# A routing phase whose shared expert runs two sequences behind the routing

### Which function is being tuned?

```python
logits = (flat @ gate_W.T).astype(jnp.float32)
probs = jax.nn.softmax(logits, axis=-1)
top_v, top_i = jax.lax.top_k(probs, K)            # K = 2 of 8 experts
gates = jnp.zeros((T, e), probs.dtype).at[jnp.arange(T)[:, None], top_i].set(top_v)
...
gs = jax.nn.silu(jnp.einsum('bsd,ndf->nbsf', hidden_states, w1_s))
us = jnp.einsum('bsd,ndf->nbsf', hidden_states, w3_s)
shared = jnp.einsum('nbsf,nfd->bsd', gs * us, w2_s) / w1_s.shape[0]
return alpha * shared + (1.0 - alpha) * routed
...
x = x + 0.5 * _L1_ffn_ref(_layernorm(x, axis=-1), ...)
```

### What was edited?

The shared expert's products for a sequence move two bodies (LATE = 2) behind its routing, so the phase has 22 bodies where it had 20; the transposed activations get four buffers instead of one. VectorE fills the block table inside body 17, behind the slots of the last sequence and before the last two hidden tiles. All eight pads are issued on SP's queue. In the core of the diff, `live(b)` is true for 0 <= b < 16:

```diff
+LATE = 2
...
-        rt = Route(ph, c, 1, ROWS_DEEP)
+        rt = Route(ph, c, 1, ROWS_DEEP, 2 + LATE)
...
-        bodies = range(SEQS + 4)
+        bodies = range(SEQS + 4 + LATE)
...
-            blocks_of.pad(nc, sp, mybir.EngineType.SP, t, range(0, EXPERTS, 2))
+            blocks_of.pad(nc, sp, mybir.EngineType.SP, t, range(EXPERTS))
...
-                if live(i - 2):
-                    middle(i - 2)
+                if live(i - 2 - LATE):
+                    middle(i - 2 - LATE)
                 f.combine(nc, dve, i, i % DEEP)
-                if live(i - 3):
-                    add_shared(i - 3)
+                if live(i - 3 - LATE):
+                    add_shared(i - 3 - LATE)
                 for part in range(rt.choice_parts):
                     rt.choices(nc, dve, i - 1, (i - 1) % ROWS_DEEP, logit_ps, part)
                     rt.take_slots(nc, dve, i - 2, (i - 2) % ROWS_DEEP, count_ps, part)
-            dve.wait_ge(rt.slots.sem, rt.slots.after(SEQS - 1))
-            blocks_of.fill(nc, dve)
+                if i == SEQS + 1:
+                    dve.wait_ge(rt.slots.sem, rt.slots.after(SEQS - 1))
+                    blocks_of.fill(nc, dve)
...
+                if live(i - 1) and i - 1 >= rt.turned:
+                    act.wait_ge(s_up.sem, s_up.after(i - 1 - rt.turned))
                 rt.take_hT(nc, act, i - 1, hT_ps)
                 rt.double(nc, act, i - 1, (i - 1) % ROWS_DEEP)
-                if live(i - 1):
-                    act.wait_ge(s_up.sem, s_up.after(i - 1, 1))
-                    if i >= 2:
-                        act.wait_ge(s_hid.sem, s_hid.after(i - 2))
+                b = i - 1 - LATE
+                if live(b):
+                    act.wait_ge(s_up.sem, s_up.after(b, 1))
+                    if b >= 1:
+                        act.wait_ge(s_hid.sem, s_hid.after(b - 1))
                     nc.scalar.activation(sg[:, :, :], up_ps[0], ACT.Silu).then_inc(s_silu.sem, 1)
                 rt.gate_exp(nc, act, i - 1, (i - 1) % ROWS_DEEP)
-            blocks_of.pad(nc, act, mybir.EngineType.Activation, t, range(1, EXPERTS, 2))
...
                     rt.transpose(nc, pe, b, b % ROWS_DEEP, hT_ps)
                     rt.logits(nc, pe, b, logit_ps)
+                b = i - 1 - LATE
+                if live(b):
                     if b >= 1:
                         pe.wait_ge(s_hid.sem, s_hid.after(b - 1))
                     for w in range(2):
                         for m in range(CHUNKS):
                             ins = nc.tensor.matmul(up_ps[w][:, m, :], c.w[:, at + w * FF + m * P:at + w * FF + (m + 1) * P],
-                                                   rt.hT[:, :], start=True, stop=True)
+                                                   rt.hT[:, b % rt.turned, :], start=True, stop=True)
                         ins.then_inc(s_up.sem, 1)
-                b = i - 2
+                b = i - 2 - LATE
                 if live(b):
                     pe.wait_ge(s_hid.sem, s_hid.after(b))
```

More of the change, by code:

```diff
@@ L454, with __init__ @@
 class Route:
-    def __init__(self, ph, c, layer, deep=DEEP):
-        self.c, self.layer, self.k = c, layer, layer + 1
+    def __init__(self, ph, c, layer, deep=DEEP, turned=1):
+        self.c, self.layer, self.k, self.turned = c, layer, layer + 1, turned
         E = EXPERTS
@@ L463, in __init__ @@
         self.rs = ph.sb("r_rs", [P, 2, 2])
-        self.hT = ph.sb("hT", [P, 2 * P])
+        self.hT = ph.sb("hT", [P, turned, 2 * P])
         self.l, self.u = ph.sb("l", [P, 2, E]), ph.sb("u", [P, 2, E])
@@ L561, in take_hT @@
         if self.layer:
-            ins = nc.scalar.activation(self.hT[:, :], bank[:, 0:2 * P], ACT.Copy)
+            ins = nc.scalar.activation(self.hT[:, b % self.turned, :], bank[:, 0:2 * P], ACT.Copy)
         else:
-            ins = nc.scalar.activation(self.hT[:, :], bank[:, 0:2 * P], ACT.Identity, bias=self.c.col[:, B2:B2 + 1],
+            ins = nc.scalar.activation(self.hT[:, b % self.turned, :], bank[:, 0:2 * P], ACT.Identity, bias=self.c.col[:, B2:B2 + 1],
                                        scale=self.c.col[:, G2:G2 + 1])
@@ L570, in logits @@
         for t in range(2):
-            ins = nc.tensor.matmul(bank[:, t * EXPERTS:(t + 1) * EXPERTS], self.hT[:, t * P:(t + 1) * P],
+            ins = nc.tensor.matmul(bank[:, t * EXPERTS:(t + 1) * EXPERTS], self.hT[:, b % self.turned, t * P:(t + 1) * P],
                                    self.c.gw[:, self.layer, :], start=True, stop=True)
```

### What did one profiled run look like?

One profiled execution on the slowest core, in us unless ns is written; L12 is line 12 of the kernel. 1 busy time (PEld: TensorE's weight loads), 2 busy tenths in 40 slices (PEclk: granted clock), 3 DMA queues, 4 the chain that ended last, 5 costly groups with the idle time before them and its releaser, 6 DMA issues. The chain is left out here.

```text
span 2115.7 us, 53114 instructions
## 1 busy us (share of the span) xinstructions
PE 1755.4 (83%) x19000; PEld 1326.6 (63%) x19000; DVE 1332.0 (63%) x4591; ACT 1063.2 (50%) x1898; POOL 814.2 (38%) x1124
## 2 busy tenths in 40 slices
PE   2788886957998888887697979995899995999994
PEld 1355445944555544454696869994355553999994
DVE  4799973227887788996327854443588886234444
ACT  1577763424666677776245634442355553234441
POOL 4355523432323345542345743333235544003331
PEclk8799997967999999999798989997799997999997
DMA  6454521234443443341224311113444531101114
GB/s 144 106 134 124 127 74 46 62 92 99 114 117 101 106 103 99 99 115 27 59 56 118 107 53 49 49 50 78 100 123 134 134 100 54 30 23 50 49 50 139
DMA packets 216026, 184.87 MB, mean 87 GB/s; under 512 B 25281, under 2 KB 190657, under 8 KB 215754
## 3 DMA queue, kind: packets, MB, share of 16 engines
q1 hardware_dynamic: 192776, 147.67, 27.7%
q0 software_dynamic: 13184, 27.42, 4.0%
q10 hardware_dynamic: 9810, 6.39, 1.1%
HBM read 98.91 MB, written 84.62 MB: 87 GB/s over the span
## 5 line engine op out<-in xcount | busy, mean ns | idle before, releaser
L996 ACT ACTIVATE prob<-ps 128x1024 f32<-128x1024 f32 (+2 forms) x512 | 454.6, 888 | 298.5 <-PE ps L1312 294.7
L1136 DVE TENSOR_REDUCE m<-ps 128x4 f32<-128x1024 f32 (+1 forms) x384 | 416.9, 1086 | 122.5 <-PE ps L1294 120.3
L1725 POOL DMA_INDIRECT outs<-y,x_in x220 | 210.8, 958 | 486.9 <-DVE y L1665 371.2
L1757 PE MATMUL ps<-xT,ws 128*128 128x128 f32 x2896 | 363.3, 277 | 0.5 <-ACT xT L1686 0.5
L1757 PEld LDWEIGHTS ps<-xT,ws 128*128 128x128 f32 x2896 | 351.4, 194 | 3.2 <-ACT xT L1686 0.8
L1644 DVE TENSOR_TENSOR hidT<-sg,ps 128x512 f32<-128x512 f32 x174 | 119.5, 687 | 282.1 <-ACT sg L1676 282.1
L1773 PE MATMUL ps<-w,hidT 128*128 (+1 forms) x2016 | 266.5, 275 | 1.2 <-DVE hidT L1644 1.2
L1294 PE MATMUL ps<-k,q 48*128 48x256 bf16 (+3 forms) x2048 | 193.7, 269 | 84.7 <-DVE m L1136 46.4
L1330 PE MATMUL ps<-prob,v 128*32 128x256 f32 (+4 forms) x4608 | 250.0, 337 | 0.3
L1773 PEld LDWEIGHTS ps<-w,hidT 128*128 128x128 f32 x2016 | 244.9, 192 | 1.7 <-issue 1.6
L1676 ACT ACTIVATE sg<-ps 128x512 f32<-128x512 f32 x174 | 103.9, 597 | 273.3 <-PE ps L1757 273.3
(11 more groups left out here) (300 smaller groups left out, 3054.7 us busy)
## 6 DMA issues: line engine op xcount, KB each, us to landing
parts<-part SPq DMA_DIRECT2D x128, 192.0 KB
q<-parts SPq DMA_DIRECT2D x128, 192.0 KB, 3.5
k<-parts SPq DMA_DIRECT2D x128, 192.0 KB, 4.5
parts<-part SPq DMA_DIRECT2D x128, 128.0 KB
x_in<-rows SPq DMA_DIRECT2D x220, 66.0 KB, 1.9
parts<-part SPq DMA_DIRECT2D x128, 64.0 KB
w<-in_w SPq DMA_DIRECT2D x16, 384.0 KB, 3.7
w<-in_w SPq DMA_DIRECT2D x16, 256.0 KB, 5.3
```

Of the source, the lines that this page charges most:

```text
L996: nc.scalar.activation(prob[:, unit % 4, :, 0:width], second_ps[:, :, 0:width], ACT.Exp, scale=SCALE).then_inc(exp_done.sem, 1)
L1136: ins = nc.vector.reduce_max(m[:, :, :, u], first_ps[:, :, 0:kind.first_width].rearrange("p h (t k) -> p t h k", t=2), AX)
L1725: nc.gpsimd.indirect_dma_start(out=c.outs[:, :], out_offset=bass.IndirectOffsetOnAxis(ap=x_in[:, i % TURN, D:D + 1].bitcast(I32), axis=0), ...
L1757: ins = nc.tensor.matmul(up[w][:, f * P:(f + 1) * P], weights[:, f * P:(f + 1) * P], xT[:, (i + 1) % 4, :], start=bool(layer), stop=bool(l ...
```

### How fast was the old version?

| what | value |
|---|---|
| median of 3 runs | 2114.68 us (2108.84 to 2123.15) |
| the profiled execution's own time | 2117.52 us |
| its span | 2115.7 us |
| PE busy in the span | 1755.4 us (83%) |
| VectorE busy | 1332.0 us (63%) |
| granted TensorE clock, mean | 0.925 of full speed |
| first normalised tile of the routing phase starts at | 1118.43 us |
| last body's shared product added, end | 1235.27 us |
| first load of the expert phase starts at | 1243.01 us |
| up products of the first expert block / of a later one | 3.76 us / 1.95 us |

### What did the forecast say?

A ring of waits through one hidden tile was to hold each of 16 sequences at about 6.9 us. The phase ends 11.3 - 5.6 + 1.8 = 7.5 us later, 1.7 us comes back: 2120.5 us, range 2112 to 2128.

### What happened to the run time?

About level: a run takes 0.37% more time than it did.

The changed kernel takes 2121.54 us (median of 20 runs, 2111.88 to 2132.63) against 2114.45 us before: a ratio of 1.0037, with a 95% interval of 1.0022 to 1.0052. By that ratio it is 7.8 us more (4.7 to 11.0).

What follows compares the result with a forecast made beforehand.

Steps and rivals of the forecast that it cites:

- shared work starts later: Head of the routing phase: first shared products start two routing bodies later, +11.3 us.
- shared work then takes longer: Near the routing phase's end: sequence 14's VectorE product waits for the block table queued before it, +1.8 us.
- table gone from the end: Tail of the routing phase: the block table, 5.6 us, leaves it.
- given back at the start of the next phase: Start of the expert phase: 1.7 us back, from faster first up products and scatters that have long landed.
- The pace of a body stays: Routing phase: each of the 16 sequences still takes about 6.9 us, with one hidden tile and one pair of up banks.
- one ring of waits: Routing phase: VectorE product (1.22 us), shared up products (3.72) and down products (1.95) set the pace, 6.89 us.
- Two light bodies cost 11.3 us: Head of the routing phase: two bodies without shared work take 11.3 us together, with TensorE nearly idle.
- The table delays the hidden tile behind it by 1.8 us: VectorE's queue before sequence 14's product: the table ends about 1.8 us after the down products that product waits for.
- the mis-sized term: The 1.8 us by which the table in VectorE's queue was to make the routing phase end later.
- Give-back: Expert phase start: 1.7 us returned, as TensorE idles less before its first up products and the last scatters have landed.
- The way to no loss: Light bodies cost about 9 us and the next phase's slow start goes, 2 us more back: 2115 us.
- The rival: The strongest way to no loss: light bodies about 9 us, no slow start in the next phase, 2115 us.

### Why was the prediction right?

The main cause of the loss is that the shared expert starts two routing bodies later and no body becomes shorter for it. (A body is one turn of the phase's loop, in which each engine does its next share of the work.) A routing body without shared work took 5.60 us and the next 6.20, nearly the 6.92 us of a full one, so the first shared products start 11.78 us later. The table of expert blocks, which VectorE fills and which leaves the end of the phase, is worth 5.52 us. With the lag put back to zero and all else of the change kept, the kernel took 2113.49 us, and its ratio to the kernel before is 1.0004 (0.9992 to 1.0017), where the change's is 1.0037 (1.0022 to 1.0052).

The sum, from the first normalised tile to the expert phase's first scatter:

| step | forecast, us | measured, us |
|---|---|---|
| shared work starts later | +11.3 | +11.78 |
| shared work then takes longer | +1.8 | +3.31 |
| table gone from the end | -5.6 | -5.52 |
| given back at the start of the next phase | -1.7 | -1.81 |
| together | +5.8 | +7.76 |

The measured steps come from the marks of the two timelines. From the first up products to the last shared addition it took 114.09 us before and 117.40 us after, which is the 3.31. The -1.81 is 0.74 us less between the phase's last VectorE instruction and the next phase's first load (2.22 to 1.48) and 1.07 us less from there to its first scatter (13.01 to 11.94). The forecast sum was 1.96 us short of these marks. That the forecast time, 2120.5 us, came within 1.1 us of the median all the same is partly luck: the two medians lie 7.1 us apart, and single runs of either kernel spread over 16 us and more.

*The pace of a body stays.* Right in its size: 6.92 us after the change. The reason given was one ring of waits: VectorE's product into the single hidden tile frees the up banks (the part of PSUM that the up products fill), the up products follow, and the next product waits for the down products behind them. That was too narrow. With a second hidden tile, which takes the last of these waits out, the pace fell by 0.05 us only, to 6.87 us, and VectorE then waited 0.34 us for the logits from TensorE. Only in the first body in which no new sequence was transposed and scored did the second tile pay: 5.45 us in place of 6.92. So while new sequences come in, the ring and the routing steps beside it are about equally long, and shortening the ring alone gains next to nothing.

*Two light bodies cost 11.3 us.* Right; 11.78 us. A light body, one without shared work, is short of work for TensorE, which was busy for 5.50 of these 14.50 us, but not of steps. In the first light body after the change, VectorE waits 1.20 us for the logits, and then the choice of the two experts runs on it from 1115.57 to 1118.31 us: 2.74 of 5.60 us, in instructions of 16 elements a partition that take 0.17 us each. The Trainium skill, in "VectorE: DVE Perf Modes", section on the TRN2 errata, says that an instruction with its source in SBUF bears a fixed extra time whatever its size. The trace agrees that most of such an instruction is a fixed part: 568 elements take 0.75 us in the table, so that by an estimate from these two sizes about 0.15 of the 0.17 us would stay with no elements at all. The granted clock was 0.50 in these bodies, and their transposes and logits took 0.66 and 1.02 us, where they take 0.42 and 0.61 us in a body at a clock of 1.00.

*The table delays the hidden tile behind it by 1.8 us.* Right: the tile starts 1.98 us after the down products it needs, where 0.14 us is usual, so 1.84 us. What the sum lacked is what follows. TensorE idles for 3.26 us there, and the next up products run at a granted clock of 0.53 at first and take 5.41 us in place of 3.72: 1.69 us more. That is the mis-sized term, and most of the 1.96 us by which the sum was short. The Trainium skill, in "TensorE: Matmul & The Clock Gate", Part 1, says that a clock gate passes half or all of the array's clock pulses, as a monitor of its activity sets it; this trace agrees, with 1.00 ahead of the idle time and 0.53 behind it. The two delays make 3.53 us; the rest of the chain gives 0.22 us back, most of all in the first shared body, which is 0.59 us shorter than before from its up products to its hidden tile.

With the table filled one body later, those up products took 3.72 us again and the last shared product was added 2.95 us earlier. At the first scatter of the next phase 1.87 us of it were left, because slow products now stood at the end of this phase (2.82 us for 2.02) and at the start of the next (a second set of 2.95 us for 1.95). So a better place of the table gives back 1.87 us of the loss in the trace; the ratio to before was still 1.0023 (1.0011 to 1.0036), too near the change's 1.0037 to show the gain by the times alone.

*The first body of lag against the second.* With a lag of one sequence the kernel took 2114.17 us, a ratio of 1.0008 (0.9995 to 1.0021): the shared work started 5.54 us later, about what the table's 5.52 us pay for. That run's whole cost was 0.92 us from the first tile to the first scatter, where two bodies of lag cost 7.76 us. The second body of lag finds nothing more to hide.

*Give-back.* Right in sum, 1.7 against 1.81 us, and in part by luck. The reasons were that the next phase's first up products may run faster, and that the last scatters have long landed. The first set still ran slow, 3.65 us against 3.76; the second came to full pace, 1.95 us against 2.31. From the start of the first set to the down products behind the second that gives back 0.53 us. Another 0.54 us lie between the phase's first load and those first up products. The last 0.74 us stand ahead of that load, and there the scatters fit, though no run tested them alone: the load follows the last scatter's start by 4.24 us in the kernel before and by 4.32 us with the lag at zero, and in every kernel with a lag it follows the last VectorE instruction by 1.48 or 1.49 us.

*The way to no loss.* The rival, light bodies of about 9 us together and a next phase without a slow start, failed on both conditions, with 11.78 us and with 3.65 us for the first up products.

Open is what shortens the light bodies; no run here tried it.

### What carries over to other kernels?

Lagging one stage behind another adds the lag's bodies at one end and hides there only what stood alone at the other end: compare the length of a body without the lagged stage with the tail that it is to cover (here 5.6 and 6.2 us against one tail of 5.5 us). One body of lag nearly paid for itself and the second was a pure loss. Work that fills a gap on one engine must fit it, for an engine that waits behind it can lose more than the wait: 1.84 us of delay here brought 1.69 us of slow products with it.

### What did the runs show of the hardware?

The slow stretch moves with the idle time. With the table where the change puts it, TensorE idled 3.26 us before sequence 15's up products, and they took 5.41 us; with the table one body later they took 3.72 us, and the slow stretch stood in the last down products and the expert phase (granted clock 0.50 from 1244 to 1254 us of that trace). An idle stretch of 3.68 us before the last down products, in the kernel with a lag of one, left them at 3.75 us, near twice 2.02.

The length of one idle stretch does not tell alone where the clock falls. Before the last down products TensorE idled 1.84 us after the change, and they ran at a granted clock of 1.00 in 2.02 us. With the table one body later it idled 1.91 us there; the clock was still 1.00 in the first microsecond of the products (1240.7 to 1241.7 us) and 0.53 in the next, so it fell while TensorE was at work.
